# Weights first, operands second: the order in which SP issues a step's two loads

## What was changed

In the body of SP's loop over the steps, the wait and the issue of a step's weights are moved ahead of the waits and the issues of its operands. What is waited for, and what is loaded, stay the same.

```diff
@@ -408,6 +408,8 @@
                 kind, J, k0 = STEPS[m0]
 
                 def body(i, s):
+                    sp.wait_ge(w_lo_ready, n0 + i - 1)
+                    weights(n0 + i, n0, s, i)
                     if kind == "diag" and last_diag(n0) == n0 - 1:
                         sp.wait_ge(feat_ready, n0)
                     else:
@@ -419,8 +421,6 @@
                             sp.wait_ge(v_stored[J - 1], 16 * (br + 1))
                             sp.wait_ge(p_stored[J - 1], 16 * (br + 1))
                     operands(br, kind, J, k0 + i, s)
-                    sp.wait_ge(w_lo_ready, n0 + i - 1)
-                    weights(n0 + i, n0, s, i)
 
                 over_run(sp, n0, count, body)
```

## What the kernel has to compute

```python
B, F, E = (512, 39, 16)
I_IDX, J_IDX = np.triu_indices(F, 1)
MLP_DIMS = [2 * 741 * E, 400, 400, 400]
...
def _bilinear_all(v, W):
    proj = jnp.einsum('bfe,de->bfd', v, W)
    p = proj[:, I_IDX] * v[:, J_IDX]
    return p.reshape(v.shape[0], -1)
...
def _forward(x, emb, sen_w1, sen_b1, sen_w2, sen_b2, Wb1, Wb2, mw0, mb0, g0, be0, mw1, mb1, g1, be1, mw2, mb2, g2, be2, mw3, mb3):
    xe = emb[x + OFFSETS[None, :]]
    z = jnp.max(xe, axis=2)
    a = jax.nn.relu(jax.nn.relu(z @ sen_w1.T + sen_b1) @ sen_w2.T + sen_b2)
    x_sen = a[:, :, None] * xe
    x_con = jnp.concatenate([_bilinear_all(xe, Wb1), _bilinear_all(x_sen, Wb2)], axis=1)
    h = x_con
    for w, b, g, be in ((mw0, mb0, g0, be0), (mw1, mb1, g1, be1), (mw2, mb2, g2, be2)):
        h = jax.nn.relu(_bn(h @ w.T + b, g, be))
    return h @ mw3.T + mb3
```

## The kernel as it stood

| what | before |
| --- | --- |
| time, median of 3 | 523.84 us |
| time of the profiled execution | 524.51 us |
| its span in the profile | 522.7 us |
| PE busy | 486.5 us (93%) |
| DVE busy | 349.0 us (67%) |
| ACT busy | 214.4 us (41%) |
| the three matmul lines' share of the chain that ended last | 73% |
| DMA moved | 82.36 MB, mean 158 GB/s |

### Its profile

How to read it: one execution, slowest core, us unless ns; L and a number is a source line. 1 busy time by engine, 2 the same in 40 slices (tenths; PEclk the granted TensorE clock), 3 DMA queues, 4 the chain that set the end, 5 groups by cost and what they waited for, 6 DMA issues and landing times.

```text
span 522.7 us, 6753 instructions
## 1 busy us (share of the span) xinstructions
PE 486.5 (93%) x2596; PEld 461.6 (88%) x2598; DVE 349.0 (67%) x306; ACT 214.4 (41%) x199; POOL 119.7 (23%) x102
## 2 busy tenths in 40 slices
PE   4687779699999999999999999999999999999987
PEld 3676778699999989999999999999999999999652
DVE  5355553956578768775558786757777886863685
ACT  3662331434333453434524425233334333333654
POOL 7777788887300000000000000000000000000250
PEclk9898979799999999999999999999999999999999
DMA  5352965851644664454759955524358534621000
GB/s 118 119 149 65 304 136 203 279 173 53 219 153 150 216 196 147 143 204 157 252 178 368 274 186 190 149 87 135 134 188 252 166 109 141 188 70 50 0 0 1
DMA packets 36631, 82.36 MB, mean 158 GB/s; under 512 B 6252, under 2 KB 9846, under 8 KB 36607
## 3 DMA queue, kind: packets, MB, share of 16 engines
q1 hardware_dynamic: 30015, 74.07, 45.2%
q10 hardware_dynamic: 3904, 7.28, 3.9%
q0 software_dynamic: 2688, 0.69, 1.1%
HBM read 72.51 MB, written 7.15 MB: 152 GB/s over the span
## 4 chain that ended last, share of the span: by engine, by line
PE 80%; DVE 7%; DMA 4%; SPq 3%; ACT 3%; issue 2%; ACTq 0%
PE looked L941 25%; PE looked L943 24%; PE looked L942 24%; DMA w_raw<-in_w 3%; DVE stats L817 1%; SPq L341 1%; PE looked L877 1%; PE looked L913 1%; DVE norm L829 1%; DVE feat_lo L792 1%; DVE halves L689 1%; ACT feat L619 1%; DVE w_lo L789 1%; ACT w_hi L581 1%; DMA blocks<-emb_t 1%
## 5 line engine op out<-in xcount | busy, mean ns | idle before, releaser
L941 PE MATMUL looked<-w_hi,feat_hi 128*128 128x400 f32 (+1 forms) x732 | 256.6, 351 | 15.6 <-DVE feat_lo L792 9.9
L943 PE MATMUL looked<-w_hi,feat_lo 128*128 128x400 f32 (+1 forms) x732 | 254.0, 347 | 0.0
L942 PE MATMUL looked<-w_lo,feat_hi 128*128 128x400 f32 (+1 forms) x732 | 253.7, 347 | 0.0
L941 PEld LDWEIGHTS looked<-w_hi,feat_hi 128*128 128x128 f32 (+1 forms) x732 | 139.5, 191 | 20.8 <-issue 19.3
L789 DVE TENSOR_TENSOR w_lo<-w_raw,w_hi 128x1600 fp32r<-128x1600 f32 (+2 forms) x50 | 82.5, 1650 | 104.5 <-ACT w_hi L581 104.5
L581 ACT ACTIVATE w_hi<-w_raw 128x1600 fp32r<-128x1600 f32 (+2 forms) x50 | 70.1, 1401 | 181.8 <-PE looked L943 141.7
L942 PEld LDWEIGHTS looked<-w_lo,feat_hi 128*128 128x128 f32 (+1 forms) x732 | 139.3, 190 | 0.8 <-issue 0.7
L943 PEld LDWEIGHTS looked<-w_hi,feat_lo 128*128 128x128 f32 (+1 forms) x732 | 139.2, 190 | 0.0
L458 POOL DMA_INDIRECT rows_b<-in_emb,table_row x84 | 106.5, 1267 | 25.6 <-issue 25.3
L792 DVE TENSOR_TENSOR feat_lo<-feat,feat_hi 128x2048 fp32r<-128x2048 f32 (+2 forms) x50 | 103.4, 2068 | 0.5 <-ACT feat_hi L583 0.5
L726 DVE TENSOR_TENSOR feat<-proj_t,opB 128x2048 f32<-128x2048 f32 (+1 forms) x41 | 85.1, 2076 | 9.5 <-DMA opB<-blocks 9.5
(11 more groups left out here) (114 smaller groups left out, 219.6 us busy)
## 6 DMA issues: line engine op xcount, KB each, us to landing
w_raw<-in_w SPq DMA_DIRECT2D x30, 800.0 KB
w_raw<-in_w SPq DMA_DIRECT2D x20, 600.0 KB
opB<-blocks SPq DMA_DIRECT2D x30, 256.0 KB, 2.6
opB<-blocks SPq DMA_DIRECT2D x7, 768.0 KB, 4.7
opB<-blocks SPq DMA_DIRECT2D x8, 512.0 KB, 4.2
blocks<-emb_t ACTq DMA_DIRECT2D x7, 512.0 KB, 3.3
opB<-blocks SPq DMA_DIRECT2D x3, 1024.0 KB, 8.4
blocks<-proj_t ACTq DMA_DIRECT2D x7, 256.0 KB, 3.4
```

The lines of the kernel that those rows point to most:

```text
L941: pe.matmul(out, hi, w_hi[0:R, s, q, :], start=start, stop=False)
L942: pe.matmul(out, hi, w_lo[0:R, s, q, :], start=False, stop=False)
L943: last = pe.matmul(out, lo, w_hi[0:R, s, q, :], start=False, stop=False)
```

## Timing with the edit

The edit cost 1.0% of the run time.

The changed kernel takes 530.14 us (median of 6 runs, 527.5 to 530.83) against 524.13 us before (median of 6, 522.89 to 526.48). The ratio is 1.0100, with a 95% interval of 1.0074 to 1.0126: slower by 1%, about 6 us, and outside the predicted range of 519.5 to 526.5 us.

A forecast was written before the change was run, and what follows sets the result against it. PE was taken as busy all the time at full clock from 110 us on, so only the start-up could change: -2.0 us at step 4 plus 0.8 at step 2, about -1 us, giving 522.9 us, range 519.5 to 526.5.

The forecast's parts named there:

- There the loads have slack, and their order should move nothing: From 110 us on, where PE is busy 190.00 of 190 us in the stretch shown: load order changes nothing.
- The loss at step 2: Start-up: operands land last, at about 63.3 us, so step 2 starts at 69.8 or 70.0 against 69.1, 0.8 us lost.
- The gain at step 4: Start-up: weights load some 15 us earlier, feat_hi follows the product at once, PE starts step 4 about 2 us earlier.
- the 1 us that the forecast had for gain and loss together: Start-up: -2.0 us at step 4 plus 0.8 us at step 2, about -1 us.
- The rival given: Start-up: step 3 weights delay step 2 operands 4 us instead of 2; step 2 loses 3 us, 525.5 us; no own chance.
- the prediction's chances: Whole kernel: faster by over 1% 0.07, within 1% 0.87, slower by over 1% 0.06.

## Review

### Why the prediction was wrong

The main cause of the measured outcome: in the two diag steps of block 3 (steps 17 and 43 of 52) the operands land too late for PE. With the weights first in these two steps alone the kernel took 530.38 us, as much as the whole change (530.14 us); with the operands first again in these two alone it took 523.16 us, 1.4 us less than the kernel before on the same chip (524.52 us).

1. **"There the loads have slack, and their order should move nothing": this step failed.** In its place the runs showed two single holes on PE, of 1.33 and 2.83 us, and a loss of 5.9 us from these two steps alone. It was said of everything behind 110 us and rested on PE being busy for 190.00 of 190 us. That a stretch is full shows that no load is late now; it does not show by how much each one is early. The slack differs by step, and the steps with the longest loads were not looked at one by one. A diag step of block 3 has 11 operand transfers, issued over some 6 us, and 4 tiles, ahead of which PE has only a 3-tile step to work on. In the kernel before, the operands of step 17 were first issued at 176.27 us, 3.0 us before w_lo of step 15 ended (177.83 + 1.41 = 179.24). In the new order SP waits for that w_lo first, then takes 0.5 us to issue the weights (177.79 to 178.32 in the trace after), and the 800 KB are then ahead of the operands on the DMA. From first issue to product, a kernel that has the late wait in these two steps but not the weights in front took 10.85 us, and one with the weights in front 13.52 us: 2.7 us more. That adds up to 6.2 us at step 17; by the same reading 3.1 + 0.5 + 1.6 = 5.2 us at step 43.

2. **How much slack there was can be read from the holes.** In the trace after, w_lo of step 15 begins 1.48 us earlier than before (176.35 against 177.83), so the product of step 17, at 188.48 before, would have come at 187.00. It came at 191.53, 4.5 us later, and PE stood still for 1.33 us: it could have come 3.2 us late at no cost. At step 43 it came at 403.83 instead of 398.99 (399.09 less the 0.10 us by which that trace is ahead there), 4.8 us late for a hole of 2.83 us: 2.0 us to spare. There was some slack ahead of the product too: before, the last operand of step 17 landed at 186.4 us, 2.1 us before the product, for which DVE came free only then, and that of step 43 at 398.5 us, 0.6 us before it. So the operands had 5.3 and 2.6 us to spare. They landed some 6.6 and 5.4 us later, counted from the end of w_lo two steps earlier, and what is left over are the holes, 1.3 and 2.8 us. The diag step of block 1 in the second branch (step 29) has the same 11 transfers, but a 4-tile step ahead of it: its product came 2.5 us later (298.15 against 295.67), and PE didn't wait. That the longer step ahead is the reason is argued, not tested.

3. **The loss at step 2 (0.8 us forecast, as the operands land behind the weights) was there.** Counted from PE's first matmul of step 0, step 2 began 25.26 us later before (69.11 less 43.85) and 27.06 us later after (70.35 less 43.29), 1.8 us instead of 0.8. Other traces with the old order there have 25.2 to 26.1 us, those with the new one 25.9 to 27.3, so the loss is about 1 us, with the traces of one order up to 1.4 us apart.

4. **The gain at step 4 (about 2 us forecast, as the weights no longer land last) was there, but smaller.** Counted from PE's first matmul of step 0, step 4 began at 52.4 to 53.4 us in three traces with the old order up to there, and at 51.6 us in the trace with the weights first in steps 4 to 7 alone: 0.8 to 1.8 us. That kernel took 521.49 us, 3.0 us less than before; a mean clock of 0.986 instead of 0.980 goes with a part of it. In the three traces with the whole new order up to there (the changed kernel twice, and the one with the operands first again in steps 17 and 43) step 4 began at 51.9 to 52.6 us, 0.8 us earlier in the mean than in the three with the old order, against the 1 us that the forecast had for gain and loss together. So the sum for the start-up was about right, as far as traces that differ by a microsecond can show it. The 1.5 us by which the first trace of the changed kernel was ahead at step 17 are not that gain: 0.6 us of it was there at PE's first matmul of step 0, and most of the rest came from the clock, whose mean from 96 to 110 us was 0.90 instead of 0.80, worth 1.4 us. The hole ahead of step 4 was 3.21 us there instead of 5.31; that the shorter hole kept the clock up is not shown.

5. **The rival given, that the weights of step 3 share the DMA with the operands of step 2 and make them 4 us late instead of 2, came half way.** Counted from PE's first matmul of step 0, the product of step 2 began at 17.3 us before (61.16 less 43.85) and at 20.4 us after (63.64 less 43.29), 3.0 us later, while PE's start of the step lost about 1 us, not 3. The time given for it, 525.5 us, is not its own sum either: 523.84 - 2 + 3 is 524.8 us. The loss lay elsewhere, behind 110 us, and nothing in the prediction's chances was worked out for that place.

6. **The clock can add as much again to a hole, and not in every run.** The first trace after is 3.0 us longer than the one before: -1.5 by step 17 (point 4), +1.33 and +2.83 at the two holes, 0.3 us unplaced. Its clock stayed at 1.00 behind both. In the trace of the kernel with the weights first in the two steps alone, holes of 1.64 and 2.66 us were each followed by a clock of 0.78 and 0.79 for some 8 us, worth 1.7 us each. In a second trace of the changed kernel it fell behind one of the two. In the three traces without a hole at these steps it stayed at 1.00 from 112 to 478 us. The changed kernel's runs fit: 527.5 and 527.7 us at mean clocks of 0.983 and 0.981, the other four 529.75 to 530.83 us at 0.977 to 0.974. That these four lost the clock at the two holes is argued from this; none of the four was traced. The Trainium skill, page "TensorE: Matmul & The Clock Gate", section "What's actually happening", has it that "the default state is throttled, and activity releases the throttle", and that the number of slow matmuls at a kernel's start differs from run to run. These traces agree in kind, in the middle of a full stretch: a hole of 1.64 us ahead of step 17 was followed by a clock of 0.78, one of 1.33 us in another run by 1.00.

That transfers issued later to one queue come behind the earlier ones is seen in the numbers of point 1: the same operand issues took 13.52 us to the product with 800 KB in front and 10.85 us without. The Trainium skill, page "DMA: Bandwidth & Descriptors", section "Two DMAs through the same engine are not ordered", says that within one queue of one DMA engine descriptors start in order but are pipelined; these numbers agree.

### What to carry to other kernels

When two loads go through one queue in order, the one issued second inherits the waits of the first and the time of its bytes. Put first the one with less slack, step by step: here weights first pays where operands wait for a store anyway (in steps 4 to 7 alone: 521.49 us against 524.52), and costs 1% where eleven operand transfers come behind a short step (two steps alone: 530.38 us). A stretch in which PE is 100% busy says nothing of how near to the edge each load is; before forecasting "no change" there, follow the heaviest step's load from issue to use, and compare the delay that the change gives it with what is left.

### What the runs showed of the hardware

A hole of 1.64 us between steps of dense matmuls, or of 2.64 or 2.66 us, was followed by a granted clock of 0.78 to 0.80 over the next 8 us, in which PE ran partly at 1.2 GHz: matmuls of 400 columns then start 0.33 us apart instead of 0.18. Holes of 1.16, 1.33, 1.62, 2.83 and 3.24 us in other runs were followed by none of it. So holes of like length, in the same place of the program (2.66 and 2.83 us ahead of step 43), cost 1.7 us more in one run than in another, and one trace is not enough to price them.
